# A routed FFN whose expert outputs are weighted per row and added into the output by indirect transfers

### Which function is being tuned?

```python
# x: 4 x 256 x 128, so 1024 tokens (8 tiles of 128), D = 128; 8 experts of width 512, 2 chosen for each token
x = x + xattn(layernorm(x), ctx, mask, ...)             # cross attention, 16 heads, 64 keys
h = layernorm(x)
gate_probs = softmax(h @ Wg + bg)
_, top_idx = top_k(gate_probs, 2)
selected = gate_probs * one_hot(top_idx, 8).sum(-2)
selected = selected / (selected.sum(-1, keepdims=True) + 1e-08)
hid = gelu(einsum('bsf,efh->bseh', h, W1) + b1)
expert_out = einsum('bseh,ehf->bsef', hid, W2) + b2
x = x + einsum('bsef,bse->bsf', expert_out, selected)   # the share of each chosen expert
```

### What was edited?

`y_slots`, its reading back and the sums at the end are gone. The residual `x1` of the three routed batches is stored to the output early. Each slot row carries, behind its 128 values, the row number of its token (now the same for both choices) and its share. VectorE multiplies a block's rows by their shares when it copies them to `y_rows`, and the indirect transfers go to the output's rows with `compute_op=ALU.add`. The two transfers of one block are issued together; those of the next block wait until both have landed. The shares of batches 0 and 1 are worked out on GpSimd, before `send(0)` and `send(1)`, that of batch 2 on VectorE ahead of `x3_lo`.

```diff
 # sync engine
+            for b in range(RB):
+                t = slice(TB * b, TB * (b + 1))
+                sp.wait_ge(x1_ready, b + 1)
+                sp.dma_start(out_t[:, t, :], x1[:, t, :]).then_inc(x1_sent, 16)
             sp.wait_ge(sent, 16 * TOP * RT)
...
-            sp.dma_start(y_first, y_slots[0:CAP].rearrange("(t p) d -> p t d", p=P)).then_inc(ld_first, 16)
-            sp.dma_start(y_second, y_slots[CAP:2 * CAP].rearrange("(t p) d -> p t d", p=P)).then_inc(ld_second, 16)
-            for h in range(2):
-                sp.wait_ge(out_ready, h + 1)
-                sp.dma_start(out_t[:, RT // 2 * h:RT // 2 * (h + 1), :], y_out[:, RT // 2 * h:RT // 2 * (h + 1), :]).then_inc(stored, 16)
             sp.wait_ge(y_summed, TB * E)
             sp.dma_start(out_t[:, RT:T, :], x1[:, RT:T, :]).then_inc(stored_last, 16)
-            sp.wait_ge(stored, 32)
+            sp.wait_ge(y_added, 32 * NB)
 # GpSimd
+            def shares(b):
+                t = slice(TB * b, TB * (b + 1))
+                pool.wait_ge(cand_ready, b + 1)
+                pool.tensor_tensor(less[:, t, :], cand[:, t, 1, :], cand[:, t, 1, 0:1].to_broadcast([P, TB, E]),
+                                   ALU.subtract).then_inc(less_ready, 1)
+                pool.wait_ge(gate_exp_done, b + 1)
+                link(pool.tensor_tensor(gsum[:, t, :], gate[:, t, 0:E // 2], gate[:, t, E // 2:E], ALU.add))
...
+                link(pool.tensor_tensor(norm[:, t], norm[:, t], minus_one[:], ALU.pow))
+                link(pool.tensor_tensor(x2n[:, t, :, P + 1], gate[:, t, 0:TOP], norm[:, t].unsqueeze(2).to_broadcast([P, TB, TOP]), ALU.mult))
...
             pool.wait_ge(ids_ready, 1)
+            shares(0)
+            second_rstd(2)
             pool.wait_ge(blanked, 16)
             send(0)
-            second_rstd(2)
+            shares(1)
             send(1)
             second_rstd(3)
             send(2)
...
             for n in range(NB):
-                pool.wait_ge(y_copied, n + 1)
+                pool.wait_ge(y_copied, 2 * (n + 1))
+                if n:
+                    pool.wait_ge(y_added, 32 * n)
+                else:
+                    pool.wait_ge(x1_sent, 16 * RB)
                 for s in range(2):
-                    pool.indirect_dma_start(y_slots[:], bass.IndirectOffsetOnAxis(ap=x_in[:, n, s, P:P + 1].bitcast(U32), axis=0),
-                                            y_rows[:, n % 4, s, :], None, bounds_check=TOP * CAP - 1, oob_is_err=False).then_inc(y_sent[n % 4], 16)
-
-            pool.wait_ge(share_ready, 1)
-            pool.wait_ge(ld_first, 16)
...
-            weighted(y_first, 0)
-            link(pool.tensor_tensor(x1[:, 0:RT, :], x1[:, 0:RT, :], y_first, ALU.add))
-            pool.wait_ge(ld_second, 16)
-            weighted(y_second, 1)
-            for h in range(2):
-                t = slice(RT // 2 * h, RT // 2 * (h + 1))
-                pool.tensor_tensor(y_out[:, t, :], x1[:, t, :], y_second[:, t, :], ALU.add).then_inc(out_ready, 1)
+                    pool.indirect_dma_start(out_rows, bass.IndirectOffsetOnAxis(ap=x_in[:, n, s, P:P + 1].bitcast(U32), axis=0),
+                                            y_rows[:, n % 4, s, :], None, bounds_check=CAP - 1, oob_is_err=False,
+                                            compute_op=ALU.add).then_inc(y_added, 16)
 # VectorE: shares(2) between places(2) and x3_lo; in take_y
                     if n >= 4:
-                        dve.wait_ge(y_sent[n % 4], 32 * (n // 4))
-                    dve.tensor_copy(y_rows[:, n % 4, :, :], bank[7][:, 0:BS].rearrange("p (s d) -> p s d", s=2)).then_inc(y_copied, 1)
+                        dve.wait_ge(y_added, 32 * (n - 3))
+                    for k in range(2):
+                        dve.tensor_scalar(y_rows[:, n % 4, k, :], bank[7][:, k * D:(k + 1) * D], x_in[:, n, k, P + 1:P + 2], None,
+                                          ALU.mult).then_inc(y_copied, 1)
```

More of the change, by code:

```diff
@@ L153, in build @@
         x2T = xnT[:].rearrange("p h q -> p (h q)")
-        y_first = xnT[:].rearrange("p h q -> p (h q)")[:, 0:RT * D].rearrange("p (t d) -> p t d", t=RT)
-        y_second = xn[:, 0:RT, :]
         cand = sb("cand", [P, T, 2, E])
@@ L162, in build @@
         place = sb("place", [P, RT, TOP], U32)
-        less = sb("less", [P, T, 2, E])
-        gate = sb("gate", [P, T, 2, E])
-        gsum = sb("gsum", [P, T])
+        less = sb("less", [P, T, E])
+        gate = sb("gate", [P, T, E])
+        gsum = sb("gsum", [P, T, E // 2])
         norm = sb("norm", [P, T])
-        share = sb("share", [P, T, TOP])
+        minus_one = sb("minus_one", [P, TB])
+        share = sb("share", [P, TB, TOP])
         part_sel = sb("part_sel", [P, TB, TOP, E])
@@ L185, in build @@
         x_slots = nc.dram_tensor("x_slots", [(ENT + 1) * BS, ROW], F32)
-        y_slots = nc.dram_tensor("y_slots", [TOP * CAP, D], F32)
         w_at = (nc.sbuf_base + 31) // 32 * 32
@@ L199, in build @@
         hid_lo = k_mem[:, RING * HT:2 * RING * HT].rearrange("p (r q) -> p r q", r=RING)
-        y_out = x_sb
         ld_x = [sem(f"ld_x{h}") for h in range(NH)]
@@ L240, in build @@
             "gate_done", "chosen_ready", "before_ready", "rank_done", "placed"))
-        cand_less, gate_exp_done, share_ready = sem("cand_less"), sem("gate_exp_done"), sem("share_ready")
+        cand_ready, less_ready, gate_exp_done, share_ready = (sem(n) for n in ("cand_ready", "less_ready", "gate_exp_done", "share_ready"))
         ids_ready, blank_ready, blanked, sent = sem("ids_ready"), sem("blank_ready"), sem("blanked"), sem("sent")
@@ L258, in build @@
         stored_last = sem("stored_last")
-        y_sent = [sem(f"y_sent{r}") for r in range(4)]
-        ld_first, ld_second = sem("ld_first"), sem("ld_second")
-        out_ready = sem("out_ready")
+        x1_sent, y_added = sem("x1_sent"), sem("y_added")
         x_t = x.rearrange("b (t p) d -> p (b t) d", p=P)
         out_t = out.rearrange("b (t p) d -> p (b t) d", p=P)
+        out_rows = out.rearrange("b s d -> (b s) d")
         block = stack.enter_context(nc.Block())
@@ L365, in _ @@
                 sp.dma_start(x_in[:, E + i, :, :], slots_n[1:ENT + 1][bass.ds(entry, 1)].rearrange("a p s c -> (a p) s c")).then_inc(ld_slots[E + i], 16)
-            for r in range(4):
-                sp.wait_ge(y_sent[r], 32 * len(range(r, NB, 4)))
-            sp.dma_start(y_first, y_slots[0:CAP].rearrange("(t p) d -> p t d", p=P)).then_inc(ld_first, 16)
-            sp.dma_start(y_second, y_slots[CAP:2 * CAP].rearrange("(t p) d -> p t d", p=P)).then_inc(ld_second, 16)
-            for h in range(2):
-                sp.wait_ge(out_ready, h + 1)
-                sp.dma_start(out_t[:, RT // 2 * h:RT // 2 * (h + 1), :], y_out[:, RT // 2 * h:RT // 2 * (h + 1), :]).then_inc(stored, 16)
             sp.wait_ge(y_summed, TB * E)
             sp.dma_start(out_t[:, RT:T, :], x1[:, RT:T, :]).then_inc(stored_last, 16)
-            sp.wait_ge(stored, 32)
+            sp.wait_ge(y_added, 32 * NB)
             sp.wait_ge(stored_last, 16)
@@ L457, in _ @@
             pool.iota(blank[:, :, P:ROW].bitcast(I32), pattern=[[0, 2], [0, ROW - P]], base=SKIP, channel_multiplier=0).then_inc(blank_ready, 1)
-            pool.iota(x2n[:, :, :, P:ROW].bitcast(I32), pattern=[[P, RT], [CAP, TOP], [0, ROW - P]], base=0,
+            pool.iota(x2n[:, :, :, P:ROW].bitcast(I32), pattern=[[P, RT], [0, TOP], [0, ROW - P]], base=0,
                       channel_multiplier=1).then_inc(ids_ready, 1)
@@ L463, in _ @@
             pool.memset(ones[:], 1.0).then_inc(tri_ready, 1)
+            link(pool.memset(minus_one[:], -1.0))
             def residual_input(h):
@@ L484, in second_rstd @@
                 rstd(mv2, rstd2, TB * b, TB * (b + 1)).then_inc(rstd2_ready, 1)
+            def shares(b):
[5 more added lines that the diff above has]
+                link(pool.tensor_tensor(gsum[:, t, :], gate[:, t, 0:E // 2], gate[:, t, E // 2:E], ALU.add))
+                link(pool.tensor_tensor(gsum[:, t, 0:2], gsum[:, t, 0:2], gsum[:, t, 2:4], ALU.add))
+                link(pool.tensor_tensor(norm[:, t], gsum[:, t, 0], gsum[:, t, 1], ALU.add))
+                link(pool.tensor_tensor(gsum[:, t, 0], gate[:, t, 0], gate[:, t, 1], ALU.add))
+                link(pool.tensor_scalar(norm[:, t], norm[:, t], 1e-8, 1.0, ALU.mult, ALU.mult))
+                link(pool.tensor_tensor(norm[:, t], norm[:, t], gsum[:, t, 0], ALU.add))
+                link(pool.tensor_tensor(norm[:, t], norm[:, t], minus_one[:], ALU.pow))
+                link(pool.tensor_tensor(x2n[:, t, :, P + 1], gate[:, t, 0:TOP], norm[:, t].unsqueeze(2).to_broadcast([P, TB, TOP]), ALU.mult))
             def send(b):
+                if b == RB - 1:
+                    pool.wait_ge(share_ready, 1)
                 pool.wait_ge(placed, b + 1)
@@ L523, in _ @@
             for n in range(NB):
-                pool.wait_ge(y_copied, n + 1)
-                for s in range(2):
```

(61 more changed lines are left out.)

### What did one profiled run look like?

How to read it: one execution, slowest core, us unless ns; L and a number is a source line. 1 busy time by engine, 2 the same in 40 slices (tenths; PEclk the granted TensorE clock), 3 DMA queues, 4 the chain that set the end, 5 groups by cost and what they waited for, 6 DMA issues and landing times.

```text
span 167.4 us, 2694 instructions
## 1 busy us (share of the span) xinstructions
PE 133.9 (80%) x835; PEld 114.8 (69%) x835; DVE 121.7 (73%) x302; ACT 90.8 (54%) x204; POOL 100.8 (60%) x131
## 2 busy tenths in 40 slices
PE   4859649997878893669995798999999999998500
PEld 3634438665756772548994797999999999998400
DVE  5698885849799989744379589888768886777600
ACT  3138728484653521104966077667777778888000
POOL 7874989999082273657996420256446565660590
PEclk9999956999999998555699699999999999999975
DMA  4505999995000010001474899401000000004104
GB/s 138 121 16 105 258 339 333 343 338 180 2 0 0 0 36 32 32 32 48 105 176 97 298 419 417 184 28 39 27 28 25 28 25 4 0 2 136 56 0 127
DMA packets 19273, 19.15 MB, mean 114 GB/s; under 512 B 1953, under 2 KB 17100, under 8 KB 18618
## 3 DMA queue, kind: packets, MB, share of 16 engines
q1 hardware_dynamic: 16834, 11.57, 24.2%
q0 software_dynamic: 2048, 7.24, 12.3%
q10 hardware_dynamic: 376, 0.16, 0.3%
HBM read 7.82 MB, written 6.42 MB: 85 GB/s over the span
## 4 chain that ended last, share of the span: by engine, by line
PE 48%; DVE 24%; POOL 10%; issue 6%; DMA 4%; ACT 4%; POOLq 1%; DVEq 0%
PE bank L1238 16%; PE bank L1252 14%; PE bank L1025 4%; DVE sumT L770 4%; DVE nmax L754 3%; PE bank L1076 3%; DMA xnT<-y_slots 3%; POOL x_slots L492 2%; DVE x_mem L693 2%; DVE k_blk L960 2%; PE bank L1036 2%; DVE nm_cols L763 2%; PE bank L1219 2%; PE bank L1207 2%; PE bank L1061 1%
## 5 line engine op out<-in xcount | busy, mean ns | idle before, releaser
L526 POOL DMA_INDIRECT y_slots<-y_rows,probs_mem x26 | 25.6, 983 | 26.0 <-DVE y_rows L947 21.4
L960 DVE TENSOR_TENSOR k_blk<-bank,k_blk 128x512 fp32r<-128x512 f32 x42 | 28.7, 684 | 8.0 <-ACT k_blk L659 8.0
L654 ACT ACTIVATE bank<-bank,bias_cols 128x256 f32<-128x256 f32 x64 | 25.9, 446 | 15.5 <-PE bank L1238 15.1
L1252 PE MATMUL bank<-k_blk,w_hl 128*128 128x256 f32 x192 | 30.5, 297 | 4.2 <-DVE k_blk L960 3.9
L1252 PEld LDWEIGHTS bank<-k_blk,w_hl 128*128 128x128 f32 x192 | 25.6, 196 | 6.7 <-issue 5.5
L659 ACT CAST k_blk<-bank 128x512 fp32r<-128x512 f32 x42 | 25.1, 601 | 0.0
L479 POOL TENSOR_TENSOR w_hl<-w_raw,w_hl 128x512 fp32r<-128x512 f32 x16 | 20.0, 1272 | 0.0
L1238 PE MATMUL bank<-x_hi,w_hl 128*128 128x256 f32 x64 | 16.7, 328 | 0.0
L492 POOL DMA_INDIRECT x_slots<-x2n,place x12 | 11.8, 987 | 7.3 <-DVE place L826 4.4
L1076 PE MATMUL bank<-probs_mem,v_blk 128*128 128x256 f32 x64 | 15.5, 383 | 0.1
L1238 PE MATMUL bank<-xT_hi,w_hl 128*128 128x256 f32 x64 | 15.2, 300 | 0.0
(11 more groups left out here) (176 smaller groups left out, 304.8 us busy)
## 6 DMA issues: line engine op xcount, KB each, us to landing
w_raw<-in_L_ffn_W SPq DMA_DIRECT2D x16, 256.0 KB, 5.8
x_slots<-blank SPq DMA_DIRECT2D x1, 3300.0 KB, 16.1
q_st<-w_hl POOLq DMA_DIRECT2D x2, 1024.0 KB, 5.6
w_dyn<-w_hl POOLq DMA_DIRECT2D x2, 1024.0 KB, 7.7
probs_mem<-x_slots SPq DMA_DIRECT2D x13, 132.0 KB, 2.4
w_last<-w_hl POOLq DMA_DIRECT2D x1, 1024.0 KB, 8.9
x_mem<-in_x SPq DMA_DIRECT2D x2, 256.0 KB, 4.1
y_slots<-y_rows,probs_mem POOLq DMA_INDIRECT x26, 2.2
```

Source lines behind the costliest of these rows:

```text
L526: pool.indirect_dma_start(y_slots[:], bass.IndirectOffsetOnAxis(ap=x_in[:, n, s, P:P + 1].bitcast(U32), axis=0), y_rows[:, n % 4, s, :], N ...
L654: act.activation(bank[j % RING][:, cols], bank[j % RING][:, cols], ACT.Gelu_apprx_tanh, bias=b1_of(st, c0 + k)).then_inc(gelu_done, 1)
L960: dve.tensor_tensor(hid_lo[:, j % RING, :], bank[j % RING][:], hid_hi[:, j % RING, :].bitcast(F32), ALU.subtract).then_inc(lo_ready, 1)
L1252: ins = pe.matmul(bank[5 - st % 2][:, 0:BS], weights_of(st, a)[:, w], h[:, j % RING, k * BS:(k + 1) * BS], start=(c0 + k == 0 and m == 0), ...
```

### What were the times without the change?

| | before |
|---|---|
| time, median of 3 runs | 168.86 us |
| the profiled execution | 169.31 us |
| its span in the trace | 167.4 us |
| busy: PE / DVE / POOL / ACT | 133.9 / 121.7 / 100.8 / 90.8 us |
| chain that ended last, by engine | PE 48%, DVE 24%, POOL 10%, issue 6%, DMA 4%, ACT 4% |
| L526, indirect transfers to `y_slots` | 26, 983 ns each on POOL, 2.2 us from issue to landing |
| L492, indirect transfers to `x_slots` | 12, 987 ns each on POOL |

### What was expected?

The chain of adds, not TensorE, was to set the end: first scatter 109.5, 12 periods of 4.7 (56.4), last block 1.3 + 2.1 + 0.8, 1.0 to the end, span 171; plus 1.5 to the median, 172.5 us, range 163 to 180.

### Faster or slower?

New time over old: 1.155, so slower.

The changed kernel takes 195.55 us (median of 4 runs, 193.14 to 197.68) against 168.58 us before: 1.155 times as long (95% interval 1.141 to 1.170). The profiled execution took 193.14 us with a span of 191.2 us; it is the shortest of the four.

What follows compares the result with a forecast made beforehand.

Steps and rivals of the forecast that it cites:

- the sum for one period of that chain: Routed blocks: 1.3 us between issues, 2.1 to landing, about 0.5 to wake and issue, 0.8 for adding; 4.7 us per block.
- the start of the chain: First scatter of results: expected 1.5 us later, at 109.5, after GpSimd's added share operations for two batches.
- The add's longer landing: Each block's adds: estimated 0.8 us beyond a plain write, since each output row is read first; no row showed it.
- waking: Between a block's landing and the next block's adds: about 0.5 us to wake and issue.
- the 3.11 us that GpSimd idled before its second send: GpSimd ahead of the second send: only part of the share work was expected to fit into this idle time.
- The last block and the end: After 12 periods: the last block's 1.3 + 2.1 + 0.8 us, then 1.0 us to the end.
- The 1.5 us between span and median: Added to the forecast span of 171 us to reach the median time of 172.5 us.
- removing about 16 us behind the last landing: Kernel's end: reading back, sums and last store go, but dense steps end near 158 us, their store not before about 161.
- The strongest way to the other side: Adds land as fast as plain writes: period 3.9 us, last landing near 160, time 162 us; chance of faster overall 0.33.
- VectorE's wait for a place in the ring of 4: VectorE in the routed blocks: this wait was said to come only just into play at the 4.7 us period.

### Why was the prediction wrong?

The main cause first: the two choices of a token now meet in one row of the output, so each block's adds must wait for the landing of the block before, and an adding transfer is slower than a plain one by 0.58 us on GpSimd and about 1 us in the time to landing. From one block to the next this chain takes 5.4 to 6.1 us, 5.74 us on average over 12 periods, where TensorE needs 3.1 to 3.5. With the wait and the add both taken away (plain writes to two rows for each token, their sum left out) the kernel took 171.25 us instead of 195.55; with only one of them taken away 171.06 us (no wait) and 177.26 us (no add). The second cause is the shares, which GpSimd works out ahead of its sends: 6.8 us between otherwise equal kernels with them and without them (171.25 and 164.44 us). Against the two stand 4 to 5 us from the removal at the end (164.44 us against 169.04 for the kernel before beside it).

The prediction, 172.5 us with a range of 163 to 180, had the side of the change right, and its mechanism: the adds in a chain and not TensorE set the end. The step that failed is the sum for one period of that chain, 4.7 us, which is more than half of the error of 23 us; the second is the start of the chain, put 1.5 us later and 7.1 us later in fact. Term by term:

- The period was put at 4.7 us: 1.3 between the issues, 2.1 + 0.8 to the landing, 0.5 to wake. It measured (183.93 - 115.04) / 12 = 5.74 us, and 12 times the difference is 12.5 us, the largest term of the error. The add's longer landing, which was said to be a guess, was about right: 3.2 us measured in most blocks and 2.7 in the last five for 2.9, which makes 1.8 us over 12 periods. What was missed is that the add also holds GpSimd 1.56 us and not 0.98, so that the issues are 1.86 us apart and not 1.3: 6.7 us over 12 periods. The rest is waking, put at 0.5 us without a row behind it and 0.83 us in the trace: 4 us over 12 periods.
- The longer instruction enters a period twice, since the landing is counted from the start of the issue. In the blocks that write no row an add lands after 2.69 us and a plain write in the same chain after 2.08: the 0.61 us between them are nearly the 0.58 us of the instruction. The packets agree: the first one starts 2.13 us after an add's start (162.37 to 164.50) and 1.60 us after a plain write's (152.47 to 154.07), in both cases about 0.6 us behind the end of the instruction. A period there is 5.38 us against 4.21 us.
- The first scatter was put 1.5 us later, at 109.5; it came at 115.04, which is 5.5 us of the error. The step that failed here was that part of the share work would go into the 3.11 us that GpSimd idled before its second send. The change also moves batch 2's `second_rstd` (one over the deviation, for its layernorm) ahead of the first send, and the variances that it needs come late from VectorE: without any shares the first send started at 63.48 and not at 58.54, the sends of two batches then ran without a gap, and the idle time was gone. On top of this, 3.63 us of waiting for ScalarE's exponential, which was not counted at all, and 2.7 us of operations (61.61 to 64.27) hold the first send until 65.53, and the second batch's shares (70.54 to 73.77) stand between the two sets of sends with nothing to hide them. Without the shares the first scatter was at 108.97, so they are 6.1 us and the new order, as far as it can be told from the trace, 1.0 us.
- The last block and the end were put at 1.3 + 2.9 + 1.0 = 5.2 us from its first add; they took 191.2 - 183.93 = 7.3 us, 2.1 us more: 1.86 between the issues, 2.7 to the landing and 2.7 from there to the end, which had been put at 1.0.
- The 1.5 us between span and median were 4.35 us, since the profiled execution was the shortest of four: 1.9 us lie between its span and its own time, the rest between it and the median. The terms together are 5.5 + 12.5 + 2.1 + 2.9 = 23.0, the whole of 195.55 - 172.5.
- That removing about 16 us behind the last landing gives back little, because the dense steps end near 158 and their store near 161, was right: with shares, adds and wait all taken away the span was 162.6 us and the time 164.44.
- The strongest way to the other side, a period of 3.9 us with adds as fast as plain writes and a time of 162 us, needed more than that: with plain writes and the same wait the period was still 4.3 us, for the wake-up is 0.85 us and not 0.5, and the time 177.26.
- VectorE's wait for a place in the ring of 4 was said to come only just into play. At a period of 5.9 us it does in earnest: 16.2 us of VectorE's waiting and TensorE 7.96 busy of 12 us. By the trace it cost nothing in the end: each block's adds start about 0.8 us after the landing before them, with VectorE waiting or not. This was not tested by itself.

The wait could not be left out as long as both choices go to one row. The Trainium skill ("DMA: Bandwidth & Descriptors", section "Rules for kernel authors") says that an accumulating transfer reads its destination and writes it later, that a write that lands in between is lost, and that one has to wait for the earlier one's semaphore. No run here shows such a loss, since every kernel that added to shared rows waited; the price of the waiting is what the runs show.

### What carries over to other kernels?

Before results that meet in memory are added by the transfer itself, work out one turn of the chain that keeps them in order: both issues, the landing, the wake-up. If one turn (here 5.4 to 6.1 us) is longer than the stage that feeds it (3.5 us), the chain sets the end, and it is paid for every block, full or empty: the last five blocks here wrote no row, and from the first of their adds to the landing of the last 26 us went by (162.37 to 188.49). Leaving empty blocks out of the chain was not tried. Separate rows for each contribution keep the transfers free: the chain cost 24 us here (195.55 against 171.06 with the adds going to rows of their own, the sum left out), and leaving out the reading back and the sum brought only 4 to 5 us, as most of it was hidden behind other work. And a value that now has to travel with a row is needed when the row is sent: its whole way there (here a round trip to ScalarE and small linked operations on GpSimd) moves onto the path ahead of the sends.

### What did the runs show of the hardware?

- An indirect scatter of 128 rows of 512 bytes takes 0.98 us on GpSimd as a plain write and 1.56 us as an add, and 2.2 and 3.2 us from issue to landing, the same with a wait (1.56 us) and without one (1.56 us). The Trainium skill ("DMA: Bandwidth & Descriptors", section "Anatomy of one DMA — SWDGE (gpsimd) path") calls the time to generate descriptors small and says that many can be emitted before it shows. An add's instruction is 0.58 us longer for the same 128 rows; if that time is the generation of descriptors, which no run here separates, the trace does not agree for adds.
- The packets of GpSimd's queue rise from 2,048 to 4,960, with the plain writes back they are 2,048 again, and the bytes stay at 7.2 MB. 2,912 more over 26 scatters are 112 each. The packets in the traces show it: an add of 128 rows is 128 packets of 512 bytes and 16 of 4 bytes, the plain write of the same rows 16 packets of 4,096 bytes and 16 of 4. That the longer instruction comes from this is likely and was not tested.
- A transfer that writes no row is hardly cheaper. In the last five blocks every row number lies beyond the bound, and each add still has 128 packets, of 8 bytes. It took 1.56 us on GpSimd and 2.69 us to its landing, against 3.22 us where rows are written. A plain write without a row took 0.98 and 2.08 us.
- From the last add's start to the end of the span are 5.4 us in the kernel after (191.2 - 185.79); its landings at that time take 2.7 us. In the other 2.7 us the trace has nothing but GpSimd's closing drain, which runs from 184.22 to 191.01, 2.5 us beyond the last landing (188.49). With plain writes in the same chain the drain ends 2.6 us beyond it (175.24 and 172.67). Why it takes this long is open.
